# A redistribution of work over the slots of a pipelined attention and feed-forward loop, and a last tile transposed by TensorE

## The chip, the cores and the metric

The kernel runs on one core of a Trainium2 chip. The metric is the time of one execution on the device, in microseconds (us); the median of three runs is given. TensorE (PE) does matmuls into PSUM banks, VectorE (DVE), ScalarE (ACT) and GpSimd (POOL) work element by element, and SyncE (SP) issues all DMAs of this kernel from one queue. Every engine runs its own list of instructions in order, and they wait for each other by semaphores.

## The reference

For 32 tiles of 128 tokens with 1024 features (cut to what matters):

```python
x = x + xattn(layernorm(x), ctx, ctx, Wq, bq, Wk, bk, Wv, bv, Wo, bo)   # 32 heads, 8 K/V heads, 32 wide
x = x + ffn(layernorm(x), A_w, B_w, Wq_w, keys)

# ffn
q = x @ Wq_w.T; scores = q @ keys.T                     # 64 experts
gate = one_hot(top16(scores)) * softmax(top16 values)
z = (x @ A_w.T).reshape(64 experts, 8) * gate           # 512 products, gated
out = (z @ B_w.T) * 2
```

The attention is over the tile's own 128 context rows. Each f32 factor of a product is split into two f16 halves, high and low, and a product is three matmuls (high by high, high by low, low by high).

## The kernel before, in words

A tile passes through five stages, each one iteration of the outer loop later: "n" (normalise x, split x and the context), "a" (queries, keys and values), "b" (scores, softmax, values), "c" (output projection, first residual, second norm) and "d" (router, gate, A, B, second residual). Iteration i works on tile i+1 in stage n, i in a, i-1 in b, i-2 in c and i-3 in d. Iterations run from -1 (`FIRST`) to 34 (`LAST`); 4 to 29 are one loop of the program, the others are written out. In the first ones the weights are scaled and split as well: their largest magnitudes are spread by DVE (`weight_spread`), gathered over the partitions by a matmul of PE (`weight_peak`) and read by DVE (`weight_scale`). In `LAST` only tile 31's stage d is left.

PE's order within an iteration is a count of 56 steps (L660 to L673), eight for each of seven units: KV (0 to 7), A, Q0, W0 (24 to 31), W1, B, Q1. Every seven steps a *slot* of attention begins: the scores of one group of four heads (L608, `head_scores`), four steps later the products of probabilities and values of a group two slots older (L624 to L626, `times_values`, into the single bank `pv`). Table `TURN_AT` (L68) puts three further things between the steps: "S" at step 9 (router scores, 24 matmuls), "m" at step 23 (L578: one matmul of `kv_spread`, which is written into the tile k_stack, by ones; it gathers the largest key, value and context over the partitions) and "k" at step 50 (L504, keys transposed).

DVE (L985), ACT (L1217) and POOL (L1330) go by the same eight slots. In slot g DVE runs `head_max(g)` (L834, largest score of a row), which lets ACT do the exponentials (L1174) and the high half (L1160) of the probabilities, POOL their low half (L1328), SP the DMA transpose of both; and `head_out(g)` (L843, L848), which divides the value products and frees `pv`. The rest is put between these:

- slot 1 ends with the last heads of the older tile: `head_out(1)` completes the tile o, ACT's `out_high` (L1202) and, in slot 2, DVE's `out_low` (L856) split it, SP transposes both halves (wkv_raw<-on_h, wkv_raw<-on_l), and W0 waits for them;
- slot 2 of DVE: `out_low`, `top_k` (L947 to L959, on the scores of "S"), `head_out`, `norm_apply` of the first norm (L815), `context_max` (L780), `keys_values` (L873, L876 and `kv_spread` L883);
- slot 3 of DVE: gates and gated products, `gated_low`, the low half of Q0, `key_low` (L891 to L901, reads "m"; its second instruction is L894); slot 4: `key_low_part` (L906), for "k";
- ACT: the high half of the normalised x (`xn_h`, L1249) at the end of slot 3, the keys' high half (`key_high`, L1210) at the head of slot 4, then the context's (`context_high`);
- POOL: `norm_rstd` (L1301) after the first `probs_low` and the addition of the bias to the residual (L1341), the low half of x (`xn_l`, L1353) after `probs_low(3)`.

The normalised residual x1_norm (stage c) and the gated products (stage d) are split by ACT (L1138, L1145) and DVE (L820, L824) and transposed by SP's DMA queue (L413, into a_space and b_space), and A, the router and B read them.

## Time and profile before

| | us |
|---|---|
| median of three runs | 1594.39 (1593.15 to 1594.95) |
| the profiled execution | 1597.94 |
| its span | 1596.1 |
| outside its span | 1.84 |

The span is from the first to the last instruction in the profile; the profile is one execution, 3.55 us above the median. Times in the rows further down are counted from the span's start. A row of the timeline reads: start, duration, engine, line, operation, written tile <- read tiles, shape, count, and in brackets the idle time of the engine ahead of it with what ended it.

### The profile page before, as it was taken

How to read it: one execution, taken by the hardware profiler on the slowest of the kernel's cores; microseconds unless marked ns; L12 is line 12 of the kernel's file. 1: busy time of each engine (PE TensorE's matmuls, PEld its weight loads, DVE VectorE, ACT ScalarE, POOL GpSimd, SP SyncE). 2: the span in 40 equal slices, each digit the busy share in tenths (PEclk: the TensorE clock that was granted, in tenths of full speed). 3: DMA queues.
4: the chain of work that ended last, by engine and by line, in shares of the span. 5: the costliest groups of instructions: out<-in, count | busy, mean ns of one | idle time of the engine just before them, and what ended most of it. 6: DMA issues, size and time to landing. Idle time of an engine off the chain costs nothing.

```text
span 1596.1 us, 43711 instructions
## 1 busy us (share of the span) xinstructions
PE 1408.5 (88%) x15423; PEld 928.1 (58%) x15423; DVE 1045.1 (65%) x2234; ACT 952.8 (60%) x1996; POOL 585.3 (37%) x573
## 2 busy tenths in 40 slices
PE   1645899999999999999999999999999999999765
PEld 0534565666666665666665666566666666666432
DVE  7866566666666776666666676666666677665442
ACT  3356865656666666666666666665657666666520
POOL 1123644343444344334344333433344334343310
PEclk9768899999999999999999999999999999999888
DMA  9434597778877777777877777777787777778642
GB/s 348 168 80 91 119 164 170 176 171 191 191 173 175 163 173 174 180 173 179 194 181 176 169 163 178 172 180 171 187 194 176 172 169 166 178 165 167 142 99 60
DMA packets 578715, 268.03 MB, mean 168 GB/s; under 512 B 515020, under 2 KB 556108, under 8 KB 576877
## 3 DMA queue, kind: packets, MB, share of 16 engines
q1 hardware_dynamic: 578668, 267.43, 71.2%
q8 instruction: 27, 0.44, 0.1%
q14 instruction: 20, 0.16, 0.0%
HBM read 91.17 MB, written 33.55 MB: 78 GB/s over the span
## 4 chain that ended last, share of the span: by engine, by line
PE 68%; DVE 18%; issue 5%; ACT 4%; DMA 2%; POOL 1%; SPq 1%; DVEq 1%; ACTq 0%; POOLq 0%
PE lin L513 47%; PE lin L528 11%; PE scores L608 3%; DVE on_l L856 2%; DVE kv_max L780 2%; ACT wkv_raw L1174 2%; DVE amax L687 2%; DVE kv_max L876 1%; PE pv L625 1%; PE pv L626 1%; DVE kv L873 1%; PE pv L624 1%; DVE k_stack L883 1%; PE turn L504 1%; DVE wo_space L719 1%
## 5 line engine op out<-in xcount | busy, mean ns | idle before, releaser
L1328 POOL TENSOR_TENSOR wkv_raw<-wkv_raw 128x512 f16<-128x512 f32 x256 | 296.6, 1159 | 776.8 <-ACT wkv_raw L1160 776.8
L1174 ACT ACTIVATE wkv_raw<-scores,exp_bias,exp_scale 128x128 f32<-128x128 f32 x1024 | 385.7, 457 | 23.9
L528 PE MATMUL lin<-xt_h,wq_space 128*128 128x128 f16 x4096 | 386.3, 222 | 1.6 <-DVE wq_space L719 1.6
L513 PE MATMUL lin<-wo_space,wkv_raw 128*128 128x512 f16 x1536 | 369.1, 384 | 11.8 <-DMA wkv_raw<-on_l 11.8
L528 PE MATMUL lin<-xt_l,wq_space 128*128 128x128 f16 x2048 | 370.7, 222 | 0.0
L528 PEld LDWEIGHTS lin<-xt_h,wq_space 128*128 128x128 f16 x4096 | 320.7, 99 | 10.9 <-issue 2.0
L1169 ACT ACTIVATE exp_bias<-score_max,exp_minus 128x4 f32<-128x4 f32 x256 | 74.8, 292 | 340.2 <-DVE score_max L834 338.8
L834 DVE TENSOR_REDUCE score_max<-scores 128x4 f32<-128x512 f32 x256 | 175.9, 687 | 118.0 <-PE scores L608 117.3
L513 PEld LDWEIGHTS lin<-wo_space,wkv_raw 128*128 128x128 f16 x1536 | 140.2, 98 | 154.3 <-DMA wkv_raw<-on_l 12.4
L528 PEld LDWEIGHTS lin<-xt_l,wq_space 128*128 128x128 f16 x2048 | 203.2, 99 | 0.0
L513 PE MATMUL lin<-a_space 128*128 128x512 f16 x768 | 189.0, 383 | 9.5 <-DMA a_space<-x_l 8.5
L513 PE MATMUL lin<-b_space 128*128 128x512 f16 x768 | 182.3, 381 | 6.6 <-DMA b_space<-z_l 6.6
L843 DVE RECIPROCAL inv_sum<-pv 128x4 f32<-128x4 f32 x256 | 45.8, 179 | 214.1 <-PE pv L626 212.4
L1160 ACT ACTIVATE wkv_raw<-wkv_raw 128x512 f16<-128x512 f32 x256 | 161.3, 630 | 25.8 <-DMA pt<-wkv_raw 2.7
L624 PE MATMUL pv<-v_parts,pt 128*128 128x33 f16 x1024 | 104.6, 178 | 27.0 <-DMA pt<-wkv_raw 12.1
L513 PEld LDWEIGHTS lin<-b_space 128*128 128x128 f16 x768 | 71.6, 98 | 84.8 <-DMA b_space<-z_l 7.1
L624 PEld LDWEIGHTS pv<-v_parts,pt 128*128 128x128 f16 x1024 | 88.3, 97 | 51.7 <-issue 21.9
L513 PEld LDWEIGHTS lin<-a_space 128*128 128x128 f16 x768 | 69.4, 98 | 80.0 <-DMA a_space<-x_l 10.2
L625 PE MATMUL pv<-v_parts,pt 128*128 128x32 f16 x1024 | 103.7, 178 | 0.0
L626 PE MATMUL pv<-v_parts,pt 128*128 128x33 f16 x1024 | 103.6, 178 | 0.0
L608 PE MATMUL scores<-wkv_raw,qt 96*128 96x128 f16 x1024 | 100.8, 221 | 2.2 <-ACT wkv_raw L1151 1.7
L1341 POOL TENSOR_TENSOR wq_space<-wq_space,bo_all 128x1024 f32<-128x1024 f32 x32 | 76.1, 2379 | 69.8 <-DMA wq_space<-x 69.8
(133 smaller groups left out, 2380.2 us busy)
## 6 DMA issues: line engine op xcount, KB each, us to landing
qt<-q_kept SPq DMA_DIRECT2D x192, 128.0 KB, 2.7
x_in<-x SPq DMA_DIRECT2D x32, 512.0 KB, 3.5
ctx_raw<-ctx_t SPq DMA_DIRECT2D x32, 512.0 KB, 3.8
q_kept<-qf SPq DMA_DIRECT2D x64, 256.0 KB, 2.5
wq_space<-x SPq DMA_DIRECT2D x32, 512.0 KB, 3.8
x_kept<-wo_space SPq DMA_DIRECT2D x32, 512.0 KB, 3.5
out<-x_kept SPq DMA_DIRECT2D x32, 512.0 KB, 2.9
wq_space<-wq SPq DMA_DIRECT2D x4, 1024.0 KB, 15.7
```

The source lines that it names most:

```text
L513: m = pe.matmul(lin[b][:, :], lhs[:, k, :], rhs[:, block, :], start=(k == 0 and n == 0), stop=(k == last and n == 2))
L528: m = pe.matmul(dst, w[:, KT * h + n, e * P:(e + 1) * P], t[:, n, :], start=False, stop=(n == KT - 1 and p == 2))
L608: m = pe.matmul(scores[g % 2][:, j * P:(j + 1) * P], qt[:, j, g, :], kt[:, g, :], start=True, stop=True)
L624: pe.matmul(dst[:, 0:DH + 1], pt[:, par, j, :], v_parts[:, head, 0:DH + 1], start=True, stop=False)
L625: pe.matmul(dst[:, 0:DH], pt[:, par, j, :], v_parts[:, head, DH + 1:2 * DH + 1], start=False, stop=False)
L626: m = pe.matmul(dst[:, 0:DH + 1], pt[:, par, GROUP + j, :], v_parts[:, head, 0:DH + 1], start=False, stop=True)
L834: dve.tensor_reduce(score_max[:, par, :], heads, AX_X, ALU.max).then_inc(s_maxed, 1)
L1160: act.activation(p_h[par], probs[:, par, :], ACT.Copy).then_inc(p_hi, 1)
L1169: act.activation(exp_bias[:, g % 2, :], score_max[:, g % 2, :], ACT.Copy, scale=exp_minus[:, 0:1]).then_inc(s_biased, 1)
L1174: e = act.activation(probs[:, g % 2, head], scores[g % 2][:, head], ACT.Exp, bias=exp_bias[:, g % 2, j:j + 1], scale=exp_scale[:, 0:1])
L1328: pool.tensor_tensor(p_l[par], probs[:, par, :], p_h[par], ALU.subtract).then_inc(p_lo, 1)
L1341: pool.tensor_tensor(x_res[:, :], x_res[:, :], bo_all[:, :], ALU.add).then_inc(res_biased, 1)
```

## The change

Nothing of the arithmetic is changed but the way in which the last tile is transposed. Three things are moved or added.

First, "m" goes to step 27 in all iterations, and on DVE, ACT and POOL some jobs change their slot. DVE: `norm_apply` of the first norm to slot 0, `context_max` and `top_k` to slot 1, both ahead of `head_out`; `key_low` to slot 4, behind `head_max(4)`, and `key_low_part` behind `head_out(4)`. ACT: `xn_h` ahead of slot 3, `key_high` behind slot 4. POOL: `norm_rstd` to the head of the iteration, `xn_l` ahead of `probs_low(3)`.

Second, since "m" and the weight peaks share the bank turn[1], both get waits in the first three iterations, and the peak of weight A goes from step 29 to step 40 of iteration 1.

Third, in `LAST` the residual is transposed by PE in f32 (two groups of four, into lin[0] and lin[2]), and so are the gated products (four, into lin[0]); ACT reads the high half out of PSUM and DVE subtracts it for the low half. The router runs ahead of A there. The halves in SBUF ahead of the transposes, and SP's four DMA transposes, are left out for that tile.

```diff
-TURN_AT = {9: "S", 23: "m", 50: "k"}
+TURN_AT = {9: "S", 27: "m", 50: "k"}
...
-                if d:
+                if d and not at(i, LAST):
...
-                if c:
+                if c and not at(i, LAST - 1):
...
+            def turn_last(bank_to, src, first):
+
+                for j in range(4):
+                    t = pe.transpose(bank_to[:, j * P:(j + 1) * P], src[:, (first + j) * P:(first + j + 1) * P], ident[:, :])
+                t.then_inc(last_turned, 1)
+
...
-                    if k == 0:
+                    if k == 0 and at(i, LAST):
+                        pe.wait_ge(*emptied(i, "A"))
+                        turn_last(lin[0], z_gated[:, :, :].rearrange("p e r -> p (e r)"), 0)
+                        pe.wait_ge(last_lo, 3)
+                    elif k == 0:
...
                 if name == "m":
+                    if isinstance(i, int) and i < 3:
+                        pe.wait_ge(w_peak, (3, 5, 7)[i])
...
-                    pe.wait_ge(x1t_turned, 32 * on["d"] + 32)
+                    if at(i, LAST):
+                        pe.wait_ge(last_lo, 2)
+                    else:
+                        pe.wait_ge(x1t_turned, 32 * on["d"] + 32)
...
-            PEAK_AT = {(1, 1): WR, (1, 8): WO, (1, 29): WA, (2, 8): WB}
+            PEAK_AT = {(1, 1): WR, (1, 8): WO, (1, 40): WA, (2, 8): WB}
...
+                if n in (WR, WO, WB):
+                    pe.wait_ge(*turned(0 if n in (WR, WO) else 1, "m"))
+                if n == WA:
+                    pe.wait_ge(*turned(1, "m"))
...
+                if at(i, LAST):
+                    pe.wait_ge(ln_done[1], TILES)
+                    pe.wait_ge(*emptied(i - 1, "B0"))
+                    pe.wait_ge(*emptied(i - 1, "B1"))
+                    turn_last(lin[0], x1_norm, 0)
+                    turn_last(lin[2], x1_norm, 4)
+                    turn_step(i, on, "S")
...
-                    if step in TURN_AT:
+                    if step in TURN_AT and not at(i, LAST):
...
+            def last_low(n, bank_from, hi, lo):
+                dve.wait_ge(last_hi, n)
+                dve.tensor_tensor(lo, bank_from[:, :].rearrange("p (k t) -> p k t", k=4), hi, ALU.subtract).then_inc(last_lo, 1)
...
+            def last_high(n, bank_from, hi):
+                act.wait_ge(last_turned, n)
+                act.activation(hi, bank_from[:, :].rearrange("p (k t) -> p k t", k=4), ACT.Copy).then_inc(last_hi, 1)
```

DVE's list in the program's loop, slots 1 and 2 (the scores' maximum L834 opens each; x_in is `norm_apply`, kv_max<-ctx_raw `context_max`, the last row `kv_spread`). Before, the head of slot 2:

```order
L834 TENSOR_REDUCE score_max<-scores 128x4
L856 TENSOR_TENSOR on_l<-wq_space,on_h 128x1024
L946 ISA
L947 COPY score<-turn 128x64
L950 MAX top_a<-score 128x8
L952 TENSOR_SCALAR shifted<-score,top_a 128x64
```

Four more instructions of `top_k` follow, and then, still on DVE in slot 2, `head_out(2)` and the rest up to `kv_spread`:

```order
L843 RECIPROCAL inv_sum<-pv 128x4
L848 TENSOR_TENSOR wq_space<-pv,inv_sum 128x128
L814 REGISTER_ALU
L815 TENSOR_SCALAR x_in<-x_in,mean_var,rstd 128x1024
L779 ISA
L780 TENSOR_REDUCE kv_max<-ctx_raw 128x1
L871 ISA
L873 SCALAR_TENSOR_TENSOR kv<-lin,kv_scale,bkv_all 128x512
L876 TENSOR_REDUCE kv_max<-kv 128x2
L879 ISA
L883 TENSOR_TENSOR k_stack<-ident,kv_max 128x384
```

After, DVE's slot 1 from `head_max(1)` as far as `head_out(1)` (L874 now):

```order
L865 TENSOR_REDUCE score_max<-scores 128x4
L806 ISA
L807 TENSOR_REDUCE kv_max<-ctx_raw 128x1
L977 ISA
L978 COPY score<-turn 128x64
L981 MAX top_a<-score 128x8
L983 TENSOR_SCALAR shifted<-score,top_a 128x64
L984 MATCH_REPLACE struck<-top_a,score 128x64
L987 MAX top_b<-struck 128x8
L990 MATCH_REPLACE struck<-top_b,struck 128x64
L873 REGISTER_ALU
L874 RECIPROCAL inv_sum<-pv 128x4
```

And DVE's slot 2 from `out_low` to `kv_spread`:

```order
L887 TENSOR_TENSOR on_l<-wq_space,on_h 128x1024
L874 RECIPROCAL inv_sum<-pv 128x4
L879 TENSOR_TENSOR wq_space<-pv,inv_sum 128x128
L902 ISA
L904 SCALAR_TENSOR_TENSOR kv<-lin,kv_scale,bkv_all 128x512
L907 TENSOR_REDUCE kv_max<-kv 128x2
L910 ISA
L914 TENSOR_TENSOR k_stack<-ident,kv_max 128x384
```

`context_max` and `top_k` now stand between `head_max(1)` and `head_out(1)`, and only `out_low` and `head_out(2)` stand between `head_max(2)` and `keys_values`.

DVE's list in the loop, slots 3 and 4, where `key_low` reads "m" (the first row is `gated_low` in both). Before:

```order
L824 TENSOR_TENSOR z_l<-b_space,z_h 128x512
L863 TENSOR_TENSOR qf<-lin,qf 128x512
L891 TENSOR_REDUCE kv_max_all<-turn 128x3
L894 TENSOR_SCALAR kv_low<-kv_max_all 128x3
L897 TENSOR_SCALAR kv_undo<-kv_low 128x3
L900 RECIPROCAL kv_apply<-kv_undo 128x3
L901 TENSOR_SCALAR kv_scale<-kv_undo,undo 128x1
L832 REGISTER_ALU
L834 TENSOR_REDUCE score_max<-scores 128x4
```

After:

```order
L855 TENSOR_TENSOR z_l<-b_space,z_h 128x512
L894 TENSOR_TENSOR qf<-lin,qf 128x512
L863 REGISTER_ALU
L865 TENSOR_REDUCE score_max<-scores 128x4
L922 TENSOR_REDUCE kv_max_all<-turn 128x3
L925 TENSOR_SCALAR kv_low<-kv_max_all 128x3
L928 TENSOR_SCALAR kv_undo<-kv_low 128x3
L931 RECIPROCAL kv_apply<-kv_undo 128x3
L932 TENSOR_SCALAR kv_scale<-kv_undo,undo 128x1
```

`head_max(4)` goes ahead of the five instructions of `key_low`.

PE's list at the end of the program (from the rest of A of tile 30 through its iteration into `LAST`; turn<-wr_hl,a_space is the router). Before:

```order
L513 MATMUL lin<-a_space 128x512 x15
L513 MATMUL lin<-wo_space,wkv_raw 128x512 x48
L513 MATMUL lin<-b_space 128x512 x24
L513 MATMUL lin<-a_space 128x512 x3
L592 MATMUL turn<-wr_hl,a_space 128x64
```

After:

```order
L520 MATMUL lin<-a_space 128x512 x15
L520 MATMUL lin<-wo_space,wkv_raw 128x512 x48
L520 MATMUL lin<-b_space 128x512 x24
L502 MATMUL lin<-ident,x_norm 128x128 x8
L608 MATMUL turn<-wr_hl,a_space 128x64
```

Eight f32 transposes of x1_norm stand at the head of `LAST`, and the router ahead of all of A.

## Rows read from the trace of the kernel before

**Rows 1.** Page, busy time: us, share of the span, instructions of each engine.

```profile
PE 1408.5 (88%) x15423; PEld 928.1 (58%) x15423; DVE 1045.1 (65%) x2234; ACT 952.8 (60%) x1996; POOL 585.3 (37%) x573
```

**Rows 2.** Waits of PE, 200 to 1340 us: total us, times, longest us.

```profile
PE turn L578 <- DVE k_stack L883: 47.5, 26, 2.9
PE pv L624 <- DMA pt<-wkv_raw: 0.6, 1, 0.6
```

**Rows 3.** Timeline of PE: "m", first of W0, and scores that open an iteration.

```profile
617.72 0.32 PE L578 MATMUL turn<-k_stack,ones 128*128 128x384 bf16 x1 [1.77 <-DVE k_stack L883]
...
662.25 0.32 PE L578 MATMUL turn<-k_stack,ones 128*128 128x384 bf16 x1 [1.77 <-DVE k_stack L883]
...
663.08 0.81 PE L513 MATMUL lin<-wo_space,wkv_raw 128*128 128x512 f16 x3
...
1444.25 0.39 PE L608 MATMUL scores<-wkv_raw,qt 96*128 96x128 f16 x4
...
1486.90 0.39 PE L608 MATMUL scores<-wkv_raw,qt 96*128 96x128 f16 x4
```

**Rows 4.** Windows, iterations 3, 4: us, five engines' busy us, PEclk, DMA, GB/s.

```profile
191.50:239.70 48.20, 44.69 (x482) 29.40 (x482) 32.56 (x72) 32.74 (x70) 20.61 (x20) 0.95 0.89 160
239.70:286.10 46.40, 44.42 (x485) 28.77 (x483) 31.26 (x67) 28.35 (x60) 17.68 (x18) 0.96 0.82 170
```

**Rows 5.** Timeline of DVE, slots 1 to 2 of a loop iteration.

```profile
648.02 0.69 DVE L834 TENSOR_REDUCE score_max<-scores 128x4 f32<-128x512 f32 x1 [1.67 <-PE scores L608]
...
654.39 1.22 DVE L856 TENSOR_TENSOR on_l<-wq_space,on_h 128x1024 f16<-128x1024 f32 x1
655.52 0.22 DVE L947 COPY score<-turn 128x64 f32<-128x64 f32 x1
...
657.33 0.17 DVE L843 RECIPROCAL inv_sum<-pv 128x4 f32<-128x4 f32 x1
...
658.83 1.21 DVE L780 TENSOR_REDUCE kv_max<-ctx_raw 128x1 f32<-128x1024 f32 x1
...
661.55 0.56 DVE L883 TENSOR_TENSOR k_stack<-ident,kv_max 128x384 bf16<-128x384 f16 x1
```

**Rows 6.** Timeline of POOL, SP and DVE: the same iteration, and iteration 32.

```profile
649.89 2.35 POOL L1341 TENSOR_TENSOR wq_space<-wq_space,bo_all 128x1024 f32<-128x1024 f32 x1 [1.97 <-DMA wq_space<-x]
...
656.99 1.34 SPq L413 DMA_TRANSPOSE wkv_raw<-on_l  x1
...
1495.01 3.08 POOL L1341 TENSOR_TENSOR wq_space<-wq_space,bo_all 128x1024 f32<-128x1024 f32 x1 [3.04 <-DMA wq_space<-x]
...
1496.45 1.69 DVE L952 TENSOR_SCALAR shifted<-score,top_a 128x64 f32<-128x64 f32 x1
```

**Rows 7.** Page, DMA issues: count, median us from issue to landing.

```profile
wkv_raw<-on_l SPq DMA_TRANSPOSE x32, 3.3
```

**Rows 8.** Timeline of DVE, iterations 0 and 1.

```profile
59.36 1.95 DVE L894 TENSOR_SCALAR kv_low<-kv_max_all 128x3 f32<-128x3 f32 x1
...
104.78 1.95 DVE L894 TENSOR_SCALAR kv_low<-kv_max_all 128x3 f32<-128x3 f32 x1
...
110.27 0.68 DVE L834 TENSOR_REDUCE score_max<-scores 128x4 f32<-128x512 f32 x1
```

**Rows 9.** Timeline of PE: f32 transposes and weight peak early, the last A and B.

```profile
69.23 0.60 PE L637 MATMUL lin<-ident,pt 128*16 128x128 f32 x4
...
110.50 0.26 PE L655 MATMUL turn<-w_spread,ones 128*128 128x128 bf16 x1 [12.13 <-DVE w_spread L701]
...
1570.72 1.46 PE L513 MATMUL lin<-a_space 128*128 128x512 f16 x3 [6.07 <-DMA a_space<-x_l]
...
1585.34 6.90 PE L513 MATMUL lin<-b_space 128*128 128x512 f16 x24 [6.60 <-DMA b_space<-z_l]
```

**Rows 10.** Timeline of DVE and ACT, the last tile's gated products and their high half.

```profile
1578.84 0.75 DVE L981 SCALAR_TENSOR_TENSOR b_space<-lin,gate_inv,gate 128x512 f32<-128x512 f32 x1 [2.63 <-PE lin L513]
...
1579.62 0.63 ACT L1145 ACTIVATE z_h<-b_space 128x512 f16<-128x512 f32 x1 [4.84 <-DVE b_space L981]
```

More of the change, by code:

```diff
@@ L235, in xattn_ffn_kernel @@
         z_hi, z_lo, zt_turned = (sem(n) for n in ("z_hi", "z_lo", "zt_turned"))
+        last_turned, last_hi, last_lo = (sem(n) for n in ("last_turned", "last_hi", "last_lo"))
         ln_stats, ln_mean, ln_var, ln_rstd, ln_done = (
@@ L544, in linear_step @@
                 if unit == "A" and "d" in on:
-                    if k == 0:
+                    if k == 0 and not at(i, LAST):
                         pe.wait_ge(x1t_turned, 32 * on["d"] + 32)
@@ L556, in linear_step @@
                 if unit == "B" and "d" in on:
-                    if k == 0:
+                    if k == 0 and at(i, LAST):
[3 more added lines that the diff above has]
+                    elif k == 0:
                         pe.wait_ge(zt_turned, 32 * on["d"] + 32)
@@ L991, in iteration @@
                     first_context()
+                if at(i, LAST):
+                    last_low(1, lin[0], x1t_h[:, 0:4, :], x1t_l[:, 0:4, :])
+                    last_low(2, lin[2], x1t_h[:, 4:8, :], x1t_l[:, 4:8, :])
                 head_max(on, 0)
@@ L998, in iteration @@
                 scale_job(i, 0)
+                if n:
+                    norm_apply(0, on["n"], x_in, x_in)
                 head_out(i, on, 0)
@@ L1004, in iteration @@
                 scale_job(i, 1)
+                if a:
+                    context_max(i, on)
+                if d:
+                    top_k(i, on)
                 head_out(i, on, 1)
@@ L1011, in iteration @@
                     out_low(i, on)
-                if d:
-                    top_k(i, on)
                 head_out(i, on, 2)
-                if n:
-                    norm_apply(0, on["n"], x_in, x_in)
                 if a:
-                    context_max(i, on)
                     keys_values(i, on)
@@ L1035, in iteration @@
                 head_out(i, on, 3)
-                if d:
+                if at(i, LAST):
+                    last_low(3, lin[0], zt_h, zt_l)
+                elif d:
                     gated_low(on)
@@ L1039, in iteration @@
                     query(i, on["a"], 0)
-                    key_low(i, on)
                 scale_job(i, 3)
@@ L1046, in iteration @@
                 if a:
+                    key_low(i, on)
+                head_out(i, on, 4)
+                if a:
                     key_low_part(on)
-                head_out(i, on, 4)
                 weight_job(i, 4)
@@ L1068, in iteration @@
                 head_max(on, 7)
-                if c:
+                if c and not at(i, LAST - 1):
                     x1_low(on)
@@ L1223, in slot @@
                     probs_high(on, g)
+                if at(i, LAST):
+                    last_high(1, lin[0], x1t_h[:, 0:4, :])
+                    last_high(2, lin[2], x1t_h[:, 4:8, :])
                 if b:
@@ L1240, in iteration @@
                     gate_exponentials(on)
-                slot(3)
-                if d:
-                    gated_high(i, on)
-                if a:
-                    query_high(i, on["a"], 0)
                 if n:
@@ L1249, in iteration @@
                     act.activation(xn_h, x_in[:, :], ACT.Copy).then_inc(xn_hi, 1)
+                slot(3)
+                if at(i, LAST):
+                    last_high(3, lin[0], zt_h)
+                elif d:
+                    gated_high(i, on)
+                if a:
+                    query_high(i, on["a"], 0)
                 weight_job(i, 3)
+                slot(4)
                 if a:
                     key_high(i, on)
-                slot(4)
                 if n:
@@ L1263, in iteration @@
                 weight_job(i, 6)
-                if c:
+                if c and not at(i, LAST - 1):
                     x1_high(i, on)
@@ L1332, in iteration @@
                 a, b, c, d, n = (s in on for s in "abcdn")
+                if n:
+                    norm_rstd(0, on["n"])
                 tile_scales(i, on)
@@ L1341, in iteration @@
                     pool.tensor_tensor(x_res[:, :], x_res[:, :], bo_all[:, :], ALU.add).then_inc(res_biased, 1)
-                if n:
-                    norm_rstd(0, on["n"])
                 for g in range(1, 3):
@@ L1347, in iteration @@
                     weight_low(WA, 1, 2)
+                if n:
+                    pool.wait_ge(xn_hi, on["n"] + 1)
+                    pool.tensor_tensor(xn_l, x_in[:, :], xn_h, ALU.subtract).then_inc(xn_lo, 1)
                 probs_low(on, 3)
@@ L1350, in iteration @@
                     weight_low(WA, 3, 4)
-                if n:
-                    pool.wait_ge(xn_hi, on["n"] + 1)
-                    pool.tensor_tensor(xn_l, x_in[:, :], xn_h, ALU.subtract).then_inc(xn_lo, 1)
                 if at(i, 2):
```

## The prediction

> **What bounds the kernel now.** I read the busy shares first. TensorE (PE) works 88% of the span, the others 37 to 65% [rows 1], so PE's own gaps are what can be won. The view of waits for the steady stretch says which they are: 47.5 us in 26 waits of one line, the "m" matmul L578 for DVE's k_stack at L883 (`kv_spread`), and 0.6 us for everything else [rows 2]. The timeline gives the size of one. The steady loop repeats every 44.53 us (617.72 to 662.25), each time with 1.77 us idle ahead of "m"; the iteration that starts at 1444.25 has no such wait and lasts 42.65 [rows 3]. So a steady iteration without that wait is worth 44.54 - 42.65 = 1.89 us, not 1.77 (ends of matmuls are modelled), if nothing else comes to be late. Why "m" waits is read on DVE: in slot 2 it runs `out_low` (654.39), `top_k` (655.52), the two instructions of `head_out`, `norm_apply`, `context_max` (658.83) and only then `keys_values`, whose `kv_spread` starts at 661.55 and ends at 662.11 [rows 5]; PE has long had the KV product ready.
>
> **The change, part by part.**
>
> *"m" four steps later, DVE's slot 2 emptied.* PE then reaches "m" behind three steps of W0 and one group of `times_values`. W0 starts at 663.08 with the wait, so at about 661.1 without it; three steps of 0.65 and about 0.3 for the group put "m" at about 663.4 [rows 3]. That alone is past 662.11. And `kv_spread` moves up as well: `top_k` (655.52 to 657.33), `context_max` (1.21) and `norm_apply` (about 1.0) leave the stretch in front of it, some 4 us, so it ends near 658.2 [rows 5]. The wait goes whole, with about 5 us to spare. Queued behind "m" on PE are the rest of W0 and the scores of head 4; on DVE its reader `key_low` now stands behind `head_max(4)`, whose scores come one step after "m". Everything that hangs on it (`key_high`, `key_low_part`, `context_high`) is wanted only by "k" at step 50 and the next iteration's KV; it moves by less than it gains at the front. ACT's `xn_h` and POOL's `xn_l` move ahead of slot 3, where ACT stands idle; `probs_low(3)`, now behind `xn_l` on POOL, waits for ACT until later anyway; POOL's `norm_rstd` moves to the head of the iteration, with `tile_scales` and the first `probs_low` behind it: about 0.6 us, hidden because the DMA queue takes that transpose only several us later.
>
> *What is late next.* `norm_apply` in slot 0 falls into DVE's wait for the first `times_values`; that costs nothing. Slot 1 is the tight place. There `context_max` and `top_k` now stand ahead of `head_out(1)`, which ends the heads of the older tile; `out_high` on ACT, `out_low` on DVE, the two DMA transposes and W0's start hang on it in a row. `head_max(1)` at 648.02 takes 0.69, `context_max` 1.21, so `top_k` begins near 650.0 [rows 5]. Its third instruction (L952 now) would be due near 650.6 and meets POOL's residual bias L1341, which runs from 649.89 to 652.24. What that does is seen late in the trace: L952 took 1.69 us at 1496.45 and ended at 1498.14, just when L1341 (1495.01, 3.08) did [rows 6]. So `top_k` ends near 653.2 instead of 651.8, `head_out(1)` near 653.8, and `out_low` near 656.3 instead of 654.39 + 1.22 = 655.6: 0.65 later. The transpose of on_l was issued at 656.99 and such a one lands 3.3 us after issue, at 660.3 [rows 6, 7]. PE's new need is at 661.1: 0.8 us of slack against 0.65 of delay. I take 0.1 us of wait per iteration for W0 (bounds 0 and 0.4). For the 25 iterations from the sixth to the thirtieth: 25 x (1.89 - 0.1) = 44.8 us (bounds 37 and 47).
>
> *Iterations 3 to 5.* These last 48.2 and 46.4 us for the first two, at a mean granted clock of 0.95 and 0.96 [rows 4]: besides the waits at "m" (longest 2.9 us [rows 2]) part of each runs at the lower of the two levels. Over 42.65 they have 5.6 and 3.8 us; the fifth has about 2. I take 3 + 3 + 2 = 8 us (bounds 5 and 10): in iteration 3 POOL still ends the weight halves, and a stretch at the lower clock behind a wait goes only if the wait does.
>
> *The start.* In iteration 0 and 1 `kv_low` (L894, three numbers per row) takes 1.95 us each time [rows 8], since POOL's `xn_l` runs beside it; with `xn_l` ahead of it this falls to a fraction. In iteration 0 that chain releases "k": about 2 us. In iteration 1 PE stands 12.1 us at the weight peak of A, at step 29 [rows 9], and the spread that it waits for is made on DVE behind `key_low`, then `head_max(4)` at 110.27 starts the next exponentials. The change takes `key_low` (about 3 us with the 1.95) out from in front of both, and lets PE go on to step 40 ahead of the peak. From there DVE and ACT hand each other the halves of WO, so 3 us at the start of that chain are 3 us at its end. In iteration 2 "m" has a new wait for the last weight peak, which DVE reads only in slot 3: up to 3 us on PE, but the stretch behind it is ACT's (weight halves back to back), so I take nothing. Together 5 us (bounds 0 and 8).
>
> *The last tile.* Now A starts at 1570.72 after 6.07 us of idle PE, so B of tile 30 ended at 1564.65; A with the router takes until 1578.84; B starts at 1585.34, 5.7 us after the gated product (1578.84 + 0.75) [rows 9, 10]. After the change: DVE's second residual frees the bank (0.75 like its gated product of the same shape, to 1565.5); four f32 transposes took 0.60 at 69.23 [rows 9], with 16 columns as weights, so 0.6 to 1.1 for a group of four here; ACT's high half is 0.63 by the same step on z, DVE's low half about as long [rows 10], the second group running behind the first. The router starts near 1568.6, 2.1 us earlier. For z: 0.8 + 0.63 + 0.65 and the hand-overs make 2.4 in place of 5.7, 3.3 earlier. A began at the lower clock (1.46 us for three matmuls against 0.81 in the loop [rows 3, 9]); I let it do so again. Together 5.4 us (bounds 4 and 9, the last if A and B keep the high clock). What goes on SP is two pairs of transposes; the store of tile 30 and the copy of the residual stood behind them and move up.
>
> The Trainium skill speaks against this part: TensorE: Matmul & The Clock Gate, Part 4: PE-mode transpose, gives about 275 to 390 ns for one 128x128 bf16 transpose and says that the higher clock doesn't engage for it. By its figures the eight and the four would take about 1.5 us more than by the row, an estimate, and the result would be 1533 instead of 1531. The row of four f32 transposes at 69.23 [rows 9] is below it with 0.15 us each; no run here has one with 128 columns yet.
>
> **The sum.** 44.8 + 8 + 5 + 5.4 = 63.2 us. The profiled execution took 1597.94 us (1596.1 of span and 1.84 around it), 3.6 above the median of 1594.39; the waits in the loop repeat to 0.01 us, so I take the sum off the median: 1594.39 - 63.2 = 1531.
>
> **The rivals.**
>
> *W0 waits instead of "m".* If L952 has to let POOL's next instruction pass too (`probs_low(1)`, about 1.16, follows L1341 at once), `out_low` is 1.8 us late and W0 waits about 1.1 in each iteration. Against it: at 1496.45 L952 got in between two instructions of POOL [rows 6]. It would give 25 x 0.8 = 20, half of the 8, and 10: 1594.4 - 34 = 1560.
>
> *Only the ends gain.* If some other supply of the loop (a head's queries, the probabilities' transposes) is late as soon as PE runs 1.9 us ahead, "m"'s wait moves there whole: 63.2 - 44.8, so 1576. The other landings that I followed have 1.4 us or more to spare, and the view of waits shows only 0.6 us for all of them in 26 iterations [rows 2]. The same time would come if `kv_spread` didn't come earlier and "m" waited on; by the arrival at 663.4 against 662.11 that is excluded.
>
> *Slower.* The same row of hand-overs in slot 1, at its worst: L952 waits for two POOL instructions (1.8 in all) and `out_low` itself is held by a third (it took 1.22 undisturbed; a whole POOL instruction is 1.2 to 2.4 [rows 6]). W0's start breaks even with today from 0.8 + 1.89 = 2.7 us of delay, the whole kernel, with the 18 us at the ends, from 3.4; at 4 us it is 25 x 1.3 = 33 us lost less 18: 1609. For it speaks only that the three stand close together.
>
> **How the numbers follow.** Forecast 0.76 (its own range 1522 to 1541), W0's wait 0.12, only the ends 0.05, slower 0.03, and 0.04 for something at the clock or the start that I don't see, half of it without a measurable change. A measurement here can tell about 0.2%, 3 us, from no change. So faster 0.95, within 0.2% 0.02, slower 0.03. The low end takes all bounds together (47 + 10 + 8 + 9 = 74: 1520), the high end reaches into the first rival: 1520 to 1555.
>
> **What would show it.** The profile after should have no wait at "m" in the loop and a period of 42.65 to 42.8; L952's successor should be one of some 1.7 us in every iteration, and `out_low` 0.6 later against the scores of head 2. A wait of PE at W0 for on_l is the first rival; its mean per iteration is the error of the largest term. In iteration 1 the wait at the weight peak should fall below 5 us or go; iterations 3 and 4 should stand at a granted clock of about 1. The end, from the last B of tile 30 to the end of the span, should be 5 us shorter. I am wrong if the loop's period stays above 43.5.

## The result, and the profile after

The changed kernel takes 1539.08 us (median of four runs, 1535.81 to 1541.46) against 1594.67 for the kernel before (four runs, 1593.15 to 1596.45): a ratio of 0.965, 95% interval 0.9628 to 0.9671. It is faster, inside the range of 1520 to 1555, and 8 us above the 1531 that was forecast. The profiled execution took 1539.96 us with a span of 1538.2; the spans differ by 57.9 us, where the sum of the prediction was 63.2. (The medians differ by 55.6: the profile before stood 3.3 us above its median, the one after 0.9.)

The busy times of the page after answer to [rows 1]:

```profile
PE 1408.2 (92%) x15435; PEld 925.1 (60%) x15435; DVE 1085.1 (71%) x2235; ACT 954.6 (62%) x1997; POOL 587.5 (38%) x573
```

PE does the same work in a shorter span. DVE shows 40 us more, although its work has hardly changed (one instruction more): some of its instructions now take longer (in all 32 iterations `kv_spread` adds 37 us and `top_k`'s third instruction 39, while `kv_low` gives back 36), which is the first sign of what went differently.

The view of PE's waits, 200 to 1340 us (total us, times, longest us), answers to [rows 2]:

```profile
PE pv L640 <- DMA pt<-wkv_raw: 2.7, 9, 0.8
PE lin L520 <- DMA wkv_raw<-on_l: 2.4, 1, 2.4
```

The 47.5 us at "m" (now L591) are gone. Two new lines stand in their place, both small by this view.

The timeline of PE for a loop iteration, and slot 5 of one of the last, answers to [rows 3]:

```profile
620.21 0.39 PE L624 MATMUL scores<-wkv_raw,qt 96*128 96x128 f16 x4
...
638.66 0.81 PE L520 MATMUL lin<-wo_space,wkv_raw 128*128 128x512 f16 x3
...
640.91 0.33 PE L591 MATMUL turn<-k_stack,ones 128*128 128x384 bf16 x1
...
649.76 0.19 PE L640 MATMUL pv<-v_parts,pt 128*128 128x33 f16 x1
...
662.99 0.39 PE L624 MATMUL scores<-wkv_raw,qt 96*128 96x128 f16 x4
...
1391.95 0.39 PE L624 MATMUL scores<-wkv_raw,qt 96*128 96x128 f16 x4
...
1421.34 0.18 PE L640 MATMUL pv<-v_parts,pt 128*128 128x33 f16 x1
```

No idle time stands ahead of "m", nor of W0 (638.66). But the iteration lasts 42.78 us, not 42.61 as the one that starts at 1391.95. Slot 5's `times_values` (L640) comes 29.39 us after the scores there (1421.34 - 1391.95) and 29.55 here (649.76 - 620.21): 0.16 us of wait for pt, which the view of waits does not list. The modelled ends of matmuls cover such short waits, so they are read from starts, against an iteration that has none. In the 25 iterations six to thirty slot 5 is between 0.07 and 0.5 us late, 0.25 on average: a period of 42.86 in place of 42.61.

How that wait comes about is read on the other engines, in the iteration that starts at 620.21 (timeline of DVE, POOL, ACT and SP):

```profile
627.43 2.36 POOL L1390 TENSOR_TENSOR wq_space<-wq_space,bo_all 128x1024 f32<-128x1024 f32 x1 [1.71 <-DMA wq_space<-x]
...
628.34 1.50 DVE L983 TENSOR_SCALAR shifted<-score,top_a 128x64 f32<-128x64 f32 x1
...
632.39 1.22 DVE L887 TENSOR_TENSOR on_l<-wq_space,on_h 128x1024 f16<-128x1024 f32 x1
...
636.18 2.13 POOL L1397 TENSOR_TENSOR xn<-x_in,xn 128x1024 f16<-128x1024 f32 x1
...
636.59 2.13 DVE L914 TENSOR_TENSOR k_stack<-ident,kv_max 128x384 bf16<-128x384 f16 x1
638.64 0.68 DVE L865 TENSOR_REDUCE score_max<-scores 128x4 f32<-128x512 f32 x1
...
641.35 0.63 ACT L1202 ACTIVATE wkv_raw<-wkv_raw 128x512 f16<-128x512 f32 x1
...
642.53 1.23 DVE L855 TENSOR_TENSOR z_l<-b_space,z_h 128x512 f16<-128x512 f32 x1 [1.34 <-ACT z_h L1187]
...
645.09 1.26 SPq L414 DMA_TRANSPOSE b_space<-z_l  x1
...
646.67 1.23 SPq L384 DMA_TRANSPOSE pt<-wkv_raw  x1
```

The first two rows are what was forecast of `top_k`: its third instruction (L952 of [rows 6], now L983) runs beside POOL's residual bias, takes 1.50 us and ends at 629.84, just after L1390 ends at 629.79. The next meeting was not forecast: `kv_spread` (L914) starts 0.4 us behind POOL's `xn_l` in its new place (636.18) and takes 2.13 us in place of the 0.56 of [rows 5]. From there one thing waits for the other: `head_max(3)` (638.64), the exponentials and the high half of head 3 (641.35), behind it on ACT the high half of z, `gated_low` (642.53), SP's pair for z, and behind that pair on the queue pt of head 3, issued at 646.67 and used at 649.76.

In four of the 25 iterations (9, 12, 19 and 23) PE is late for another reason. In the one whose scores start at 577.46 (DVE, SP and PE):

```profile
585.58 1.99 DVE L983 TENSOR_SCALAR shifted<-score,top_a 128x64 f32<-128x64 f32 x1
...
592.73 1.32 SPq L414 DMA_TRANSPOSE wkv_raw<-on_l  x1
...
593.84 0.56 DVE L914 TENSOR_TENSOR k_stack<-ident,kv_max 128x384 bf16<-128x384 f16 x1
...
596.05 0.82 PE L520 MATMUL lin<-wo_space,wkv_raw 128*128 128x512 f16 x3
```

`top_k` is held longest there, on_l is issued 15.27 us after the scores and used 3.3 us later, the usual time to landing [rows 7]: W0 starts at 18.59 in place of the 18.45 above (638.66 - 620.21). `kv_spread` is not held in these four, and slot 5 is late by as much as W0 already was (0.13 to 0.22 us).

Windows of iterations 3 and 4 (as in [rows 4]: us, five engines' busy us, PEclk, DMA, GB/s):

```profile
186.26:234.63 48.37, 44.83 (x485) 28.65 (x483) 32.32 (x72) 32.74 (x70) 21.48 (x20) 0.96 0.84 159
234.63:277.55 42.92, 42.78 (x485) 28.27 (x483) 31.88 (x67) 28.31 (x60) 17.56 (x18) 1.00 0.87 185
```

Iteration 4 fell from 46.40 to 42.92 and has no stretch at the lower clock any more. Iteration 3 did not fall at all (48.20 before).

The last tile on PE answers to [rows 9]:

```profile
1514.11 1.06 PE L502 MATMUL lin<-ident,x_norm 128*128 128x128 f32 x8 [0.94 <-DVE x_kept L969]
...
1518.01 6.42 PE L520 MATMUL lin<-a_space 128*128 128x512 f16 x24
1525.34 0.66 PE L502 MATMUL lin<-ident,b_space 128*128 128x128 f32 x4 [0.91 <-DVE b_space L1012]
1527.41 6.84 PE L520 MATMUL lin<-b_space 128*128 128x512 f16 x24 [1.42 <-DVE b_space L851]
```

Each idle stretch of 6.07 and 6.60 us became two of 0.9 to 1.6 us.

### The profile page after: what moved, and what is told of

Read it like the earlier page. It is cut to its first block, busy times and chain, and to the rows that moved or that the text cites. A ratio compares the mean times of both kernels' runs of the same rounds, so it can differ in the third digit from the quotient of the medians.

```text
span 1538.2 us, 43726 instructions
## 1 busy us (share of the span) xinstructions
PE 1408.2 (92%) x15435; PEld 925.1 (60%) x15435; DVE 1085.1 (71%) x2235; ACT 954.6 (62%) x1997; POOL 587.5 (38%) x573
## 4 chain that ended last, share of the span: by engine, by line
PE 70%; DVE 10%; ACT 7%; issue 4%; DMA 4%; SPq 3%; POOL 1%; ACTq 0%; DVEq 0%; POOLq 0%
PE lin L520 43%; PE lin L535 16%; ACT wkv_raw L1216 3%; PE scores L624 3%; DMA pt<-wkv_raw 3%; SPq L414 2%; DVE amax L714 2%; PE pv L640 1%; PE pv L642 1%; PE pv L641 1%; DVE score_max L865 1%; DVE z_l L855 1%; PE turn L511 1%; DMA wkv_raw<-on_l 1%; DVE wq_space L746 1%
## 5 line engine op out<-in xcount | busy, mean ns | idle before, releaser
L520 PE MATMUL lin<-wo_space,wkv_raw 128*128 128x512 f16 x1536 | 374.2, 384 | 15.2 <-DMA wkv_raw<-on_l 15.0
L535 PE MATMUL lin<-xt_h,wq_space 128*128 128x128 f16 x4096 | 381.0, 221 | 1.3 <-DVE wq_space L746 1.3
L865 DVE TENSOR_REDUCE score_max<-scores 128x4 f32<-128x512 f32 x256 | 175.3, 685 | 112.7 <-PE scores L624 112.1
L640 PE MATMUL pv<-v_parts,pt 128*128 128x33 f16 x1024 | 104.8, 179 | 37.0 <-DVE wq_space L879 22.3
L640 PEld LDWEIGHTS pv<-v_parts,pt 128*128 128x128 f16 x1024 | 87.8, 96 | 68.9 <-issue 28.8
L874 DVE RECIPROCAL inv_sum<-pv 128x4 f32<-128x4 f32 x256 | 45.3, 177 | 101.8 <-PE pv L642 101.8
L1390 POOL TENSOR_TENSOR wq_space<-wq_space,bo_all 128x1024 f32<-128x1024 f32 x32 | 76.1, 2379 | 64.9 <-DMA wq_space<-x 64.9
```

What stands on the lines that cost most here:

```text
L520: m = pe.matmul(lin[b][:, :], lhs[:, k, :], rhs[:, block, :], start=(k == 0 and n == 0), stop=(k == last and n == 2))
L535: m = pe.matmul(dst, w[:, KT * h + n, e * P:(e + 1) * P], t[:, n, :], start=False, stop=(n == KT - 1 and p == 2))
L640: pe.matmul(dst[:, 0:DH + 1], pt[:, par, j, :], v_parts[:, head, 0:DH + 1], start=True, stop=False)
L865: dve.tensor_reduce(score_max[:, par, :], heads, AX_X, ALU.max).then_inc(s_maxed, 1)
L1390: pool.tensor_tensor(x_res[:, :], x_res[:, :], bo_all[:, :], ALU.add).then_inc(res_biased, 1)
```

## Experiments

Two theories were open. **For the loop:** `kv_spread` held by `xn_l`, together with the place of pt behind the z pair, makes the wait of slot 5. **For iteration 3:** on_l comes late for W0 as soon as "m" no longer waits. Against them stood: the DMA engines themselves are late; and, for the whole change, that one of its two halves ("m" four steps later, or the moved work) does it alone.

All the runs in one table. Period: mean of the 25 iterations six to thirty, by the starts of the scores of head 0. Tail: from those of iteration 32 to the end of the span. Each ratio is to the kernel before as measured beside that run (medians of 1594.67 to 1596.52), so the ratios compare more closely than the medians.

| run | median us | ratio to before, 95% | period | iteration 3 | tail |
|---|---|---|---|---|---|
| before | 1594.67 | 1 | 44.54 | 48.2 | 109.2 |
| before again | 1596.81 (one) | - | 44.54 | 49.7 | 108.1 |
| changed kernel | 1539.08 | 0.965 (0.9628 to 0.9671) | 42.86 | 48.4 | 103.6 |
| "m" at 27 alone | 1578.16 | 0.990 (0.988 to 0.9924) | 43.87 | 47.1 | 108.1 |
| moves without "m" | 1555.46 | 0.976 (0.9741 to 0.978) | 43.46 | 48.1 | 99.8 |
| last tile by DMA | 1546.17 | 0.968 (0.9668 to 0.9697) | 42.97 | 48.4 | 110.2 |
| `xn_l` back | 1531.29 | 0.960 (0.9588 to 0.962) | 42.64 | 46.4 | 100.4 |
| z behind pt | 1531.56 | 0.960 (0.9584 to 0.9618) | 42.64 | 48.4 | 100.0 |
| + `norm_rstd` later | 1530.67 | 0.959 (0.958 to 0.9606) | 42.65 | 48.2 | 100.1 |
| + halves later | 1529.39 | 0.958 (0.9569 to 0.9595) | 42.64 | 45.8 | 100.4 |
| + `top_k` back | 1530.04 | 0.958 (0.9567 to 0.9597) | 42.64 | 45.7 | 99.8 |

**`xn_l` back.** In the changed kernel, POOL's `xn_l` goes behind `probs_low(3)` again.

```diff
                     weight_low(WA, 1, 2)
-                if n:
-                    pool.wait_ge(xn_hi, on["n"] + 1)
-                    pool.tensor_tensor(xn_l, x_in[:, :], xn_h, ALU.subtract).then_inc(xn_lo, 1)
                 probs_low(on, 3)
                 if at(i, 2):
                     weight_low(WA, 3, 4)
+                if n:
+                    ...
```

> The changed kernel with one move undone: POOL's xn_l stands behind probs_low(3) again. Theory: in the loop of the changed kernel the wait that is left (PE's times_values of slot 5 for the landing of pt, 0.07 to 0.51 us, mean 0.23) begins with DVE's kv_spread, which takes 2.13 us beside POOL's xn_l instead of 0.56; without that overlap kv_spread takes 0.56 again, head_max(3) and the exponentials of head 3 are 1.5 us earlier, the wait goes, the loop's period is 42.61 instead of 42.86, and the time 1533.4 (25 x 0.23 less). Rival: gated_low is what counts: with xn_l behind probs_low(3) it meets two POOL instructions in a row (1.16 and 2.13), ends no earlier than now, the z transposes still stand ahead of pt(3) on the DMA queue, and the period stays at 42.8 to 42.9: 1539.

Measured: 1531.29, 7.8 us below the changed kernel, and a period of 42.61 in all but a few iterations. DVE's timeline in the iteration from 618.64 to 661.25:

```profile
635.01 0.56 DVE L914 TENSOR_TENSOR k_stack<-ident,kv_max 128x384 bf16<-128x384 f16 x1
635.49 0.68 DVE L865 TENSOR_REDUCE score_max<-scores 128x4 f32<-128x512 f32 x1
...
639.38 1.23 DVE L855 TENSOR_TENSOR z_l<-b_space,z_h 128x512 f16<-128x512 f32 x1 [0.62 <-ACT z_h L1187]
```

`kv_spread` is back at 0.56 and `head_max(3)` starts 16.85 us after the scores, against 18.43 above (638.64 - 620.21). `gated_low` still takes 1.23, beside `probs_low(3)` as before, and is not held a second time; the rival needed that. The loop's 0.22 x 25 = 5.5 us are explained. Between the two profiles iteration 3 and the tail, below, give 2.0 and 3.3 us more, and the move back also costs something: iteration 1 takes 53.3 us, 1.7 more than with `xn_l` early.

**z behind pt.** In the changed kernel, SP issues pt of head 3 ahead of z's pair.

```diff
                 turn_probs(on, 2)
+                turn_probs(on, 3)
                 if d and not at(i, LAST):
                     ...
                     turn_parts(z_hi, z_lo, on["d"] + 1, z_parts, (zt_h, zt_l), zt_turned)
-                turn_probs(on, 3)
```

> The changed kernel with SP's issues exchanged at one place: the transpose pt of head 3 ahead of the pair for z. Theory of the chain (kv_spread, head_max, exponentials, gated_low, z pair, pt): pt(3) is issued near 643.3 instead of 646.67 in the iteration that starts at 620.2, lands 3 us before slot 5 needs it, z_l lands near 649.2 and B needs it at 650.5, so no wait is left: period 42.61, time 1533.4. Rival: pt lands late because of traffic on the DMA engines, not because of its place in the queue; then it takes longer from issue to landing, or B waits for z_l instead (over 0.2 us each iteration), and the period stays at 42.8 or more: 1539 or above.

Measured: 1531.56, period 42.61 again. DVE's `kv_spread` and SP's queue in the iteration from 616.45 to 659.05:

```profile
632.83 2.37 DVE L914 TENSOR_TENSOR k_stack<-ident,kv_max 128x384 bf16<-128x384 f16 x1
...
639.84 1.23 SPq L384 DMA_TRANSPOSE pt<-wkv_raw  x1
641.44 1.19 SPq L414 DMA_TRANSPOSE b_space<-z_h  x1
642.67 1.26 SPq L414 DMA_TRANSPOSE b_space<-z_l  x1
```

Here `kv_spread` is held as long as ever (2.37), and nothing waits for it: pt is issued 23.4 us after the scores in place of 26.5 (646.67 - 620.21). So this wait needed both, the hold of 1.6 us on DVE and the pair of 2.8 us ahead on the queue; taking away either ends it. Traffic was not the cause: pt lands 3.1 us after its issue (median) in this kernel and in the changed one, and PE's waits in the loop show none of B for z.

**"m" at step 27 alone, and the moves alone.** The kernel before with the one edit, and the changed kernel with "m" at 23; in both from iteration 3 on, since the weight peaks of the first three hang on the place of "m".

```diff
-                    if step in TURN_AT:
-                        turn_step(i, on, TURN_AT[step])
+                    turns = TURN_AT if isinstance(i, int) and i < 3 else {9: "S", 27: "m", 50: "k"}
+                    if step in turns:
+                        turn_step(i, on, turns[step])
```

(23 in place of 27 in the other.)

> The kernel before with one edit: from iteration 3 on, m stands at step 27; nothing is moved on DVE, ACT, POOL, and the last tile goes by DMA. Theory: the wait at m goes (kv_spread ends at 662.11, PE is there at about 663.4), but DVE's slot 2 is as full as before, so pt of head 3 lands at about 673.1, 1.2 us behind what slot 5 would need: a period of 43.8, that is 25 x 0.7 and some 1.5 in iterations 3 to 5, 1575. Rival: the place of m alone is the gain, the moves only fill idle time: period 42.7 and 1545.

> The changed kernel with m back at step 23 from iteration 3 on; all moves on DVE, ACT and POOL and the last tile's part stay. Theory: kv_spread ends near 638.7 in the iteration that starts at 620.2 and PE reaches step 23 near 638.5, so m waits 0.2 to 0.5 us, which the slot-5 wait gives back in part: period 42.8 to 43.1, 1538 to 1546. Rival: the place of m is what took the wait away and it comes back with at least 1 us: period 43.6 or more, 1558 or above.

PE's waits, 200 to 1340 us, with "m" alone:

```profile
PE pv L624 <- DMA pt<-wkv_raw: 28.9, 27, 1.2
PE lin L513 <- DMA wkv_raw<-on_l: 3.3, 1, 3.3
```

and with the moves alone:

```profile
PE turn L591 <- DVE k_stack L915: 17.4, 22, 1.0
PE lin L520 <- DMA wkv_raw<-on_l: 2.7, 2, 2.6
```

"m" alone came out as expected: the wait leaves "m" and 1.2 us of it turns up at slot 5, period 43.87 for 43.8, time 1578 for 1575. In the moves alone neither side was right. The theory had 0.2 to 0.5 us at "m", the rival 1 and more; by the lengths of the iterations it is 0.8 to 1.2 in 22 of the 25 and next to none in three, period 43.46. Two iterations in a row, DVE and POOL, tell why:

```profile
465.42 0.56 DVE L915 TENSOR_TENSOR k_stack<-ident,kv_max 128x384 bf16<-128x384 f16 x1
...
508.09 2.18 DVE L915 TENSOR_TENSOR k_stack<-ident,kv_max 128x384 bf16<-128x384 f16 x1
...
465.48 2.49 POOL L1398 TENSOR_TENSOR xn<-x_in,xn 128x1024 f16<-128x1024 f32 x1
...
507.73 2.13 POOL L1398 TENSOR_TENSOR xn<-x_in,xn 128x1024 f16<-128x1024 f32 x1
```

At 465.42 `kv_spread` starts 0.06 us ahead of `xn_l`, takes 0.56, and that iteration lasts 42.67; at 508.09 it starts 0.36 behind, takes 2.18, and its iteration lasts 43.53. The same kernel makes the comparison by itself, and the hold is worth about 0.9 us where "m" follows closely. The theory had PE at step 23 half a microsecond too late: it is there 17.8 us after the scores where nothing waits, 638.0 in the iteration above. Of the loop's 42 us, "m" alone brings 25 x 0.67 = 17 and the moves alone 25 x 1.08 = 27. The three iterations without the hold reach 42.67 with the moves alone; so in the changed kernel the later "m" mostly covers what the hold costs.

**The last tile by DMA.** The changed kernel without its third part: every branch on `LAST` and `LAST - 1` that the change added is taken out again.

```diff
-                if d and not at(i, LAST):
+                if d:
...
-                if at(i, LAST):
-                    pe.wait_ge(ln_done[1], TILES)
-                    ...
-                    turn_last(lin[0], x1_norm, 0)
-                    turn_last(lin[2], x1_norm, 4)
-                    turn_step(i, on, "S")
```

> The changed kernel with its third part undone: the last tile's x1_norm and gated product go through ACT, DVE and the DMA transposes again, and S of the last iteration stands at step 9. Theory: only the tail changes, and from the scores of head 0 of the last iteration to the end it takes 109.2 us as in the kernel before instead of 103.6: time 1539.1 + 5.5 = 1544.6. Rival: part of the 5.5 came from the other parts (iteration 32 also has the moved issues and m), then less than 4 comes back and the time is 1543 or below.

Measured: 1546.17, 7.1 us more than the changed kernel (about 5 by the ratios), and a tail of 110.2. The idle stretches are back at 6.04 and 6.54 us ahead of A and B:

```profile
1519.62 1.46 PE L520 MATMUL lin<-a_space 128*128 128x512 f16 x3 [6.04 <-DMA a_space<-x_l]
...
1534.33 7.00 PE L520 MATMUL lin<-b_space 128*128 128x512 f16 x24 [6.54 <-DMA b_space<-z_l]
```

The times alone don't size the part, since the loop, whose code is the same in both, differs as well (42.97 and 42.86, 2.8 us in all). From the start of the last B that both have in common, tile 30's, to the end of the span, the four traces without the part take 36.4 to 37.0 us, the six other kernels that have it 28.5 to 28.6, and the changed kernel's own profile 30.3. So it is worth some 8 us in the six and 6.1 to 6.7 in the changed kernel, more than the 5.4 forecast. The kernel with z behind pt shows where the 1.8 between them lies:

```profile
1505.05 1.06 PE L502 MATMUL lin<-ident,x_norm 128*128 128x128 f32 x8 [0.94 <-DVE x_kept L969]
1508.96 6.08 PE L520 MATMUL lin<-a_space 128*128 128x512 f16 x24
1515.96 0.66 PE L502 MATMUL lin<-ident,b_space 128*128 128x128 f32 x4 [0.91 <-DVE b_space L1012]
1518.03 5.35 PE L520 MATMUL lin<-b_space 128*128 128x512 f16 x24 [1.42 <-DVE b_space L851]
```

The waits are equal to 0.01 us, but B takes 5.35 at a granted clock of 1.00 throughout, where it took 6.84 above, its first 3 us at 0.50, and A 6.08 for 6.42. With the DMA, behind 6.5 us of idle PE, B took 7.00. The changed kernel's tail of 103.6 holds another 1.8 us more than this kernel's, ahead of tile 30's B: that stretch takes 73.3 us at a mean granted clock of 0.79 there, and 71.5 at 0.83 here.

**Iteration 3.** Three kernels, each built on the one with z behind pt. First `norm_rstd` behind `tile_scales` on POOL; then also POOL's last two weight halves, in one row 2.38 us long, behind `probs_low(2)` of iteration 3; then also DVE's `top_k` behind `out_low` again.

```diff
+                tile_scales(i, on)
                 if n:
                     norm_rstd(0, on["n"])
-                tile_scales(i, on)
...
+                if at(i, 3):
+                    weight_low(WB, 6, 7)
...
                 probs_low(on, 7)
-                if at(i, 2):
-                    weight_low(WB, 6, 7)
...
-                if d:
-                    top_k(i, on)
                 head_out(i, on, 1)
...
                     out_low(i, on)
+                if d:
+                    top_k(i, on)
                 head_out(i, on, 2)
```

> The kernel with pt(3) ahead of the z pair, and POOL's norm_rstd behind tile_scales instead of ahead of it. Theory for iteration 3 (48.4 us where 45.2 was forecast): its scores of head 0 wait for exp_minus on POOL, which comes 0.9 us later than before against the start of the iteration since norm_rstd (0.55) and norm_apply's hold on exp_minus (0.64) now stand ahead of it; with the order exchanged the on_l wait at W0 (2.4 to 2.7) falls by about 0.9: iteration 3 lasts 47.5, the loop stays at 42.61, the time is 1530.7. Rival: on_l is late for the residual's bias on POOL and the transposes ahead of it on the DMA queue, whatever the start; iteration 3 stays at 48.4 and the time at 1531.6.

> The same as the run with norm_rstd behind tile_scales, and the last two weight halves that POOL makes (WB 6 and 7, 2.38 us in one row) stand behind probs_low(2) of iteration 3 instead of at the end of iteration 2. Theory: tile_scales begins about 3 us earlier, the exponentials of head 0 then wait for ACT's own last halves only (some 2 us earlier than now), and all that hangs on them, on_l too, moves by that: the wait of 2.4 to 2.7 at W0 falls below 0.7, iteration 3 lasts 46.0 to 46.5, the time is 1529. Rival: the halves come back later as a lock on DVE or a late pt(2) (POOL works 2.4 us more just there), and iteration 3 stays at 47.5 or more.

> The run with the two halves later, and DVE's top_k behind out_low again, as in the kernel before (context_max and norm_apply stay in front). What is left in iteration 3 of that run is a wait of 1.94 us at W0: top_k's third instruction is held 2.18 us by POOL's residual bias, head_out(1) ends near 199.5, ACT's on_h waits 2.35 us for it, and on_l is issued at 203.31. Theory: with top_k out of slot 1 on_h and out_low come 1.5 to 2 us earlier, the on_l transpose is then held by the pt transpose ahead of it and goes about 1.2 us earlier, the wait falls to 0.8 or less and iteration 3 to 44.7; the loop stays at 42.61 (kv_spread has 2 us to spare with m at step 27, and pt(3) 3 us): 1528.2. Rival: in the loop top_k is late for slot 2 as it was in the kernel before (kv_spread 1.8 us later, its chain to pt(3) too): a wait of PE at slot 5 or at m of 0.2 us or more comes back, period 42.8, 1533.

`norm_rstd` is not it: 48.2, with a wait of 3.0 us at W0. With the halves later iteration 3 falls to 45.8 as expected, but not by the way expected. The wait at W0 is still 1.9, since `top_k` now meets the residual bias there (L983 takes 2.18 from 195.88 on), as each iteration of the loop has it. With `top_k` back the transpose of on_l is issued at 201.43 in place of 203.31, counted from the scores 1.0 us earlier, and W0 still waits 1.7, until 207.06, so that iteration 3 takes 45.7 and not the 44.7 expected: this on_l lands 5.6 us after its issue, against 3.3 in the loop [rows 7]. In the loop `top_k`'s place makes no difference (42.61 with either), and 1530.04 and 1529.39 can't be told apart.

Most of what iteration 3 gained is the clock. Windows over the whole iteration, of the kernel with z behind pt:

```profile
183.88:232.31 48.43, 44.73 (x481) 28.61 (x482) 32.34 (x72) 32.72 (x70) 21.46 (x20) 0.96 0.85 159
```

of that with `xn_l` back:

```profile
188.41:234.83 46.42, 43.12 (x485) 28.28 (x483) 31.82 (x72) 32.32 (x69) 21.13 (x20) 1.00 0.88 166
```

and of that with the halves later:

```profile
186.40:232.24 45.84, 43.09 (x484) 28.26 (x482) 32.76 (x72) 32.59 (x70) 20.68 (x20) 1.00 0.89 168
```

With `xn_l` back W0 waits as long as in the changed kernel (2.44 against 2.43), but PE stays at the higher level and the iteration is 2 us shorter. So iteration 3 holds two separate things: a wait at W0 of 1.7 to 3.3 us that all these kernels have, "m" alone included (3.3), and a stretch at the lower clock worth about 2 us that comes around its end in some traces (in the changed kernel 209.5 to 212.9, granted clock 0.50, W0 starting at 208.9) and not in others. What decides the second, how much of the gain the later halves themselves bring, and why the transposes land so late there, stays open.

**The start.** The kernel before, traced again.

> The kernel before, unchanged, for a second trace of its start. If the 2.0 us by which the changed kernel's scores of head 0 in iteration 1 come earlier (75.22 against 77.18) are the change's, this trace has 77 again; if they are the scatter of the first loads, it has 73 to 76, and the change's part of the start is iteration 1's 3.7 us alone (55.3 before).

The scores of iteration 1 stand at 76.26 here, between the two. Over all traces they come at 75.0 to 77.2 with the old start (three) and at 73.0 to 75.4 with the new one (eight): about 1.8 us, with ranges that overlap. Iteration 1 is certain: 55.2 to 55.4 us with the old order, 51.4 to 51.7 with the new one (53.3 with `xn_l` back).

## Why the prediction was right or wrong

*The wait at "m"* goes whole, as argued. In the iteration above `kv_spread` ends at 638.72 and "m" comes at 640.91: 2.2 us to spare, not the 5 forecast; 1.6 of the difference is the hold.

*`top_k` beside the residual bias* came as read from [rows 6]: L983 takes 1.50 (0.26 where POOL is idle beside it). on_l is in time for W0 in 21 of the 25 iterations; in the four where L983 is held longest (1.94 to 1.99) W0 is 0.13 to 0.22 late, 0.03 per iteration for the 0.1 that were taken off.

*What is late next* was the step that failed: "The other landings that I followed have 1.4 us or more to spare". pt of head 3 has not: it is the supply that became late. The changed order puts `xn_l` beside `kv_spread`, and the sentence on `xn_l`'s new place looked at ACT and `probs_low(3)` alone, although [rows 8] show the same meeting (`kv_low` at 1.95 beside `xn_l`) and it was used there as a gain. The loop brought 41.9 us, not 44.8: inside its bounds, 2.9 short.

The Trainium skill, "SBUF — State Buffer", section "Who interferes with whom", says that DVE and GpSimd share one pair of SBUF ports as an exclusive lock for a whole instruction, that a DVE instruction with two SBUF inputs takes part in it (against GpSimd's reads), as a `tensor_scalar` in a two-port mode does, that the issue order decides who blocks, and that a `tensor_reduce` never contends. The rows agree: L914 is 0.56 when it starts 0.06 us ahead and 2.0 to 2.5 in the loop when it starts behind; L983, a `tensor_scalar`, ends 0.05 us after L1390 (no row shows the mode it ran in); `head_max` (L865), a `tensor_reduce`, takes 0.67 to 0.69 in all 256. Read against the new neighbours of each moved instruction, that section would have named this meeting in advance.

*Iterations 3 to 5* brought -0.2 + 3.5 + 1.8 = 5.1 us for 3 + 3 + 2. Iteration 3 is the miss: its wait moved from "m" to W0, the place of the first rival but with another cause, and the lower clock stayed around its end. The prediction had the condition (the stretch "goes only if the wait does") and counted the 3 us all the same.

*The start* brought 5.25 for 5, but 2.0 + 3.7 - 0.4 for 2 + 3 + 0, and the first of these is partly scatter. PE no longer waits at A's weight peak (12.13 before, [rows 9]), and `kv_low` there takes 0.17 in place of 1.95; but the waits for DVE's `head_out` in that iteration grow from 8.2 to 18.3 us in all, so most of that wait only moved and 3.7 us went.

*The last tile*, counted from tile 30's B to the end, brought 6.5 in the profiled runs for 5.4 (36.8 and 30.3 us); the tail as a whole is only 5.6 shorter, as iterations 32 and 33 take 0.9 longer up to there. The hand-overs are as read from rows: 0.66 for a group of four (forecast 0.6 to 1.1). The term was sized with A and B at the lower clock; in six of seven traces B keeps the higher one and the end is some 8 us shorter, towards the upper bound of 9. Which of the two comes is luck as far as the runs show.

The Trainium skill, TensorE: Matmul & The Clock Gate, Part 4: PE-mode transpose, spoke against that part: about 275 to 390 ns for one bf16 transpose, and no higher clock for it. One f32 transpose takes 272 ns by the trace, close to its 275. But the eight take 1.06 us together, since they overlap, so the 1.5 us worked out from its figures were not there. And the granted clock in both groups is 1.00, the higher of its two levels (1514.1 to 1515.2 and 1525.3 to 1526.1): the row, not the rule, decided the term.

*The rivals.* Of the first rival's wait at W0 the loop has 0.2 us in four iterations, not the 1.1 in each. The mechanism of "only the ends gain", another supply that is late once PE runs ahead, is there, but with 0.22 of the 1.9 us in the changed kernel; with "m" alone it takes 1.2. No run speaks for the way to slower: `out_low` takes 1.22, undisturbed.

**The sum:** 57.9 in place of 63.2, of which 2.9 are missing in the loop and 3.2 in iteration 3; the rest are gains of 0.8 in all. The lateness in the loop takes some 6 us, most of it at slot 5, more than the 2.9, since 2.5 had been allowed for W0 and an iteration without waits lasts 42.61, 0.04 less than the one read for the prediction. Taking away the new wait (`xn_l` back, or z behind pt) gives 1531.3 and 1531.6, below the changed kernel with intervals that don't touch; with the weight halves later too it is 1529.39, which their intervals don't tell apart. These times hold more of the last tile than the prediction counted, so that they stand at 1531 is partly chance.

## What to carry to other kernels

An instruction that is moved on one engine gets new neighbours on the others: for each move on DVE or POOL, list what now runs beside it on the other of the two, with the durations of both, and follow what hangs on the one that is held. When a wait goes, look for the next one at places that share its cause, in the order of the queues, and measure a candidate by its start against an iteration without waits, since short waits at pipelined matmuls are not listed. And run each half of a change by itself: here the smaller one turned out to cover a cost that the larger one had made.

## What the runs showed that was not expected

- 0.06 us of order on two engines decide 1.6 us of one instruction, and with that 0.9 us of an iteration: with "m" at step 23 three iterations out of 25 in the same run fall the other way.
- The same transpose lands 3.3 us after its issue in the loop and 4.6 to 5.6 us in iteration 3, by the start of the W0 that waits for it.
- Waits equal to 0.01 us are followed by matmuls at different clocks in different runs: the last B took 5.35 us in six traces and 6.84 in the seventh, iteration 3 46.4 or 48.4.
